# Graph network: one-hots stored by the GCN pass and loaded by two later passes

## The diff under test

The GCN pass keeps its fp32 one-hots in a ring of two groups, transposes them on TensorE, and ScalarE copies the transposes out and stores both forms in DRAM. In GATV2 and attention no one-hot is made, transposed or widened: SyncE loads transposes into four buffers, and one-hots into the two-group ring. The narrow path takes spans of 42 nodes for 48. Stores of window tables count on a semaphore of their own, so gathers wait for the gather table alone. TensorE waits for the loop features before the GATV2 pass.

```diff
+WIN_STORES = {GAT1: 2, GAT2: 2, GATV2: NB, ATTN: NB}
+NARROW_NODES = 42
+        kept_oh = dram("one_hots_kept", (GROUPS * P, GT * NARROW_NODES))
+        kept_t = dram("one_hots_t_kept", (GROUPS * 4 * NARROW_NODES, 4 * P))
+        def kept(path, q):
+            return path is NARROW and q in (GATV2, ATTN)
...
-        NARROW = Path(QT, 48, signal(
+        NARROW = Path(QT, NARROW_NODES, signal(
...
# SyncE, load_windows: one semaphore for windows; then, per quarter and per group
-                    sp.wait_ge(tab_stored.sem, tab_stored.at(q + 1, 0))
+                    sp.wait_ge(win_stored.sem, win_stored.at(q + 1, 0))
+                            if kept(path, q):
+                                sp.dma_start(turned(path, q, t)[:W, :], kept_t[bass.ds(gr.g * (4 * W) + t * W, W), :]).then_inc(
+                                    turned_in[t].sem, 16)
+                        if kept(path, q):
+                            if some(gr.g * 4 - 4):
+                                sp.wait_ge(agg_mm.sem, agg_mm.at(q, gr.g * 4 - 4))
+                            sp.dma_start(oh_sums[:, gr.par * GT:(gr.par + 1) * GT, :], kept_oh[...]).then_inc(
+                                bare_in[gr.par].sem, 16)
...
# TensorE, GCN pass, ahead of each quarter's sums
+                    def turn_bare(gr, u):
+                        pe.wait_ge(oh_made.sem, oh_made.at(q, gr.g * 8 + 2 * u + 1))
+                        for j in range(QT):
+                            last = tr((b_oht, b_feat)[u % 2][0:W, j * P:(j + 1) * P],
+                                      oh_sums[:, gr.par * GT + QT * u + j, :], ident)
+                        last.then_inc(bare_turned.sem, 1)
...
# TensorE, GATV2 and attention
-                        turn_one_hot(gr, 0)
+                        if not kept(path, q):
+                            turn_one_hot(gr, 0)
...
+                pe.wait_ge(loop_feats.sem, loop_feats.at(GATV2, NB))
                 softmax_pass(GATV2)
...
# ScalarE, GCN pass
+                def keep_one_hots(q):
+                    def body(gr, before):
+                        for u in range(4):
+                            act.wait_ge(bare_turned.sem, bare_turned.at(q, gr.g * 4 + u + 1))
+                            func(tq_sb[:W, u % 2, :], (b_oht, b_feat)[u % 2][:W, :], ACT.Copy).then_inc(bare_copied.sem, 1)
+                            act.wait_ge(bare_copied.sem, bare_copied.at(q, gr.g * 4 + u + 1))
+                            act.dma_start(kept_t[bass.ds(gr.g * (4 * W) + u * W, W), :], tq_sb[:W, u % 2, :]).then_inc(
+                                turned_out[u % 2].sem, 16)
+                        act.wait_ge(oh_made.sem, oh_made.at(q, gr.g * 8 + 7))
+                        act.dma_start(kept_oh[...], oh_sums[:, gr.par * GT:(gr.par + 1) * GT, :]).then_inc(bare_out[gr.par].sem, 16)
...
# VectorE, GATV2 and attention: no one-hots
-                        for t in range(4):
+                        for t in range(0 if kept(path, q) else 4):
```

More of the change, by code:

```diff
@@ L85 @@
 TABLES = {q: n for q, n in PARTS.items() if q != GCN}
-STORES = {GAT1: PARTS[GAT1] + 2, GAT2: PARTS[GAT2] + 2, GCN: NB, GATV2: 2 * NB, ATTN: 2 * NB}
+STORES = {GAT1: PARTS[GAT1], GAT2: PARTS[GAT2], GCN: NB, GATV2: NB, ATTN: NB}
+WIN_STORES = {GAT1: 2, GAT2: 2, GATV2: NB, ATTN: NB}
+NARROW_NODES = 42
 SPLIT = 12
@@ L232, in build @@
         oh_gcn = oh_mem[:, 0:2 * QT * P].rearrange("p (s e) -> p s e", s=2)
+        oh_sums = oh_mem[:, 2 * QT * P:2 * QT * P + 2 * GT * NARROW_NODES].rearrange("p (k n) -> p k n", n=NARROW_NODES)
         ohT_b = ohT[:, 0, :].bitcast(BF16).rearrange("p (s e) -> p s e", s=2)
@@ L286, in signal @@
             return Signal(sem(name), totals)
+        def kept(path, q):
+            return path is NARROW and q in (GATV2, ATTN)
         def turned(path, q, t):
-            if path is NARROW and q == GATV2:
+            if kept(path, q):
                 return ohT[:, t, :] if t < 2 else ering[:, t - 2, 0:4 * P]
@@ L295, in turned_before @@
         def turned_before(path, q, t):
-            return t - 3 if path is NARROW and q == GATV2 else t - 1
-        NARROW = Path(QT, 48, signal("accumulated_narrow", {**per_group(10), GCN: 8 * GROUPS}), 10, 8)
+            return t - 3 if kept(path, q) else t - 1
+        NARROW = Path(QT, NARROW_NODES, signal("accumulated_narrow", {**per_group(10), GCN: 8 * GROUPS}), 10, 8)
         WIDE = Path(1, P, signal("accumulated_wide", {**per_group(34), GCN: 32 * GROUPS}), 34, 32)
@@ L327, in build @@
         tab_stored = signal("table_stored", {q: 16 * n for q, n in STORES.items()})
+        win_stored = signal("windows_stored", {q: 16 * n for q, n in WIN_STORES.items()})
+        bare_turned = signal("bare_one_hot_transposed", {GCN: 4 * GROUPS})
+        bare_copied = signal("bare_one_hot_t_copied", {GCN: 4 * GROUPS})
+        turned_out = [signal(f"one_hot_t_kept{s}", {GCN: 32 * GROUPS}) for s in range(2)]
+        bare_out = [signal(f"one_hot_kept{a}", {GCN: 16 * GROUPS // 2}) for a in range(2)]
+        turned_in = [signal(f"one_hot_t_loaded{t}", per_group(16, (GATV2, ATTN))) for t in range(4)]
+        bare_in = [signal(f"one_hot_loaded{a}", {q: 16 * GROUPS // 2 for q in (GATV2, ATTN)}) for a in range(2)]
         loop_sum = signal("loop_features_added", {GATV2: 1})
@@ L457, in store, with store_windows @@
                         sp.dma_start(to, rows).then_inc(tab_stored.sem, 16)
+                    def store_windows(to, rows):
+                        sp.dma_start(to, rows).then_inc(win_stored.sem, 16)
                     if q in (GAT1, GAT2):
@@ L465, in store_tables @@
                                 sp.wait_ge(win_split.sem, win_split.at(q, 1))
-                                store(rows_in_dram(wtab[q], 0, SPLIT), wsplit[:, 0:SPLIT, :])
+                                store_windows(rows_in_dram(wtab[q], 0, SPLIT), wsplit[:, 0:SPLIT, :])
                         sp.wait_ge(win_split.sem, win_split.at(q, 2))
-                        store(rows_in_dram(wtab[q], SPLIT, NI), wsplit[:, SPLIT:NI, :])
+                        store_windows(rows_in_dram(wtab[q], SPLIT, NI), wsplit[:, SPLIT:NI, :])
                         return
@@ L477, in store_tables @@
                             store(rows_in_dram(gtab[q], i0, i1), kv_rows[:, i0:i1, :])
-                            store(rows_in_dram(wtab[q], i0, i1), q_rows[:, i0:i1, :])
+                            store_windows(rows_in_dram(wtab[q], i0, i1), q_rows[:, i0:i1, :])
                         else:
@@ L481, in store_tables @@
                         if q == GATV2:
-                            store(rows_in_dram(wtab[q], i0, i1), xr_rows[:, i0:i1, :])
+                            store_windows(rows_in_dram(wtab[q], i0, i1), xr_rows[:, i0:i1, :])
                 def windows(gr):
@@ L501, in load_windows @@
                         sp.wait_ge(loaded, 16 * LOADS)
-                    sp.wait_ge(tab_stored.sem, tab_stored.at(q + 1, 0))
+                    sp.wait_ge(win_stored.sem, win_stored.at(q + 1, 0))
+                    if kept(path, q):
+                        sp.wait_ge(hn_turned.sem, hn_turned.at(q, NB))
+                        for a in range(2):
+                            sp.wait_ge(turned_out[a].sem, turned_out[a].at(GCN + 1, 0))
+                            sp.wait_ge(bare_out[a].sem, bare_out[a].at(GCN + 1, 0))
                     def body(gr, before):
@@ L530, in body @@
                                 sp.dma_start(slot, wtab[q][bass.ds(starts[n], K), :]).then_inc(win_in[n].sem, 16)
+                        if kept(path, q):
+                            if some(gr.g * 4 - 4):
+                                sp.wait_ge(agg_mm.sem, agg_mm.at(q, gr.g * 4 - 4))
+                            sp.dma_start(oh_sums[:, gr.par * GT:(gr.par + 1) * GT, :],
+                                         kept_oh[bass.ds(gr.g * P, P), :].rearrange("p (k n) -> p k n", n=W)).then_inc(
+                                bare_in[gr.par].sem, 16)
                     each_group(sp, body)
@@ L721, in edge_features @@
                     def edge_features(gr, t):
-                        pe.wait_ge(oh_copied.sem, oh_copied.at(q, gr.g * 4 + t + 1))
+                        if kept(path, q):
+                            pe.wait_ge(turned_in[t].sem, turned_in[t].at(q, gr.g * 16 + 16))
+                        else:
+                            pe.wait_ge(oh_copied.sem, oh_copied.at(q, gr.g * 4 + t + 1))
                         if q == GATV2:
@@ L762, in aggregate @@
                             pe.wait_ge(wm_made.sem, wm_made.at(q, gr.g + 1))
-                        pe.wait_ge(oh_widened.sem, oh_widened.at(q, gr.g * 4 + u + 1))
+                        if kept(path, q):
+                            pe.wait_ge(bare_in[gr.par].sem, bare_in[gr.par].at(q, gr.half * 16 + 16))
+                        else:
+                            pe.wait_ge(oh_widened.sem, oh_widened.at(q, gr.g * 4 + u + 1))
```

(61 more changed lines are left out.)

## The computation

```python
deg_isqrt = jnp.maximum(segment_sum(ones, dst), 1.0) ** (-0.5)
x = x + gat(gat(h))                       # two edge passes, 4 heads
x = x + relu(segment_sum(norm[src]*hw[src]*edge_weight, dst)*norm + b)          # GCN
score = einsum(leaky_relu(xl[src] + xr[dst] + edge_attr @ We), att)             # GATV2
x = x + relu(graph_norm(segment_sum(softmax_by_dst(score) * xl[src], dst)))
score = einsum("edh,edh->eh", q[dst], k[src])                                   # attention
x = x + segment_sum(softmax_by_dst(score) * v[src], dst) @ Wo.T + bo
```

## The kernel as it stood

| what | value |
|---|---|
| profiled execution, and its span | 3264.89 us, 3263.1 us |
| PE, DVE, ACT, POOL busy | 2345.1, 1669.9, 553.4, 2078.6 us |
| gathers (L589) | 2080, mean 963 ns; 612.8 us of issue before 2010 of them |
| transposes of one-hots (L718) | 1664, 237.8 us of PE |
| four fp32 transposes of 128x128 (L891, at 3245.65) | 1.06 us |
| moved by DMA | 220.97 MB, mean 68 GB/s |

### Its profile

One profiled execution on the slowest core, in us unless ns is written; L12 is line 12 of the kernel. 1 busy time (PEld: TensorE's weight loads), 2 busy tenths in 40 slices (PEclk: granted clock), 3 DMA queues, 4 the chain that ended last, 5 costly groups with the idle time before them and its releaser, 6 DMA issues.

```text
span 3263.1 us, 56588 instructions
## 1 busy us (share of the span) xinstructions
PE 2345.1 (72%) x16095; PEld 2017.2 (62%) x16095; DVE 1669.9 (51%) x5229; ACT 553.4 (17%) x1463; POOL 2078.6 (64%) x2136
## 2 busy tenths in 40 slices
PE   2788888568888855555556576776766688888888
PEld 2666666556666644555555465665654577777777
DVE  5444444334444451222223778777785466656554
ACT  2222222112222220000001121111213111111111
POOL 3777777477777747777773666666652655555551
PEclk7555555555555555555555667677775555555555
DMA  3222222122222212222221222222220332222231
GB/s 113 55 54 54 55 54 54 33 54 54 54 54 54 54 36 84 78 78 78 78 78 45 86 71 75 68 76 68 71 58 30 121 87 81 82 86 85 85 86 41
DMA packets 134119, 220.97 MB, mean 68 GB/s; under 512 B 54254, under 2 KB 80301, under 8 KB 133788
## 3 DMA queue, kind: packets, MB, share of 16 engines
q0 software_dynamic: 73216, 165.41, 19.9%
q1 hardware_dynamic: 60828, 54.72, 5.6%
HBM read 204.86 MB, written 15.10 MB: 67 GB/s over the span
## 4 chain that ended last, share of the span: by engine, by line
POOL 33%; PE 27%; issue 20%; DVE 13%; DMA 2%; ACT 2%; DVEq 2%; SPq 0%; ACTq 0%; POOLq 0%
POOL gathered_rows L589 33%; PE bank L768 7%; PE bank L755 5%; DVE scores L1440 4%; PE bank L718 3%; PE bank L772 3%; PE bank L750 3%; PE bank L857 2%; DVE edge_features L1428 2%; DMA gathered_rows<-gather_table,src_index 2%; PE bank L701 1%; PE bank L862 1%; ACT one_hot_t L1062 1%; DVE running_max L1467 1%; DVE acc L1403 1%
## 5 line engine op out<-in xcount | busy, mean ns | idle before, releaser
L589 POOL DMA_INDIRECT gathered_rows<-gather_table,src_index x2080 | 2002.7, 963 | 930.4 <-issue 612.8
L768 PE MATMUL bank<-one_hot,messages 128*128 128x48 f32 x3328 | 759.5, 399 | 22.3 <-DVE acc L1403 14.0
L768 PEld LDWEIGHTS bank<-one_hot,messages 128*128 128x128 f32 x3328 | 700.4, 311 | 73.2 <-DVE acc L1403 50.8
L857 PE MATMUL bank<-one_hot,gathered_rows 128*128 128x48 f32 x832 | 201.4, 417 | 240.2 <-DMA gathered_rows<-gather_table,src_index 160.8
L718 PE MATMUL bank<-identity,one_hot 128*48 128x128 bf16 x1664 | 237.8, 302 | 148.6 <-DVE one_hot L1354 85.4
L857 PEld LDWEIGHTS bank<-one_hot,gathered_rows 128*128 128x128 f32 x832 | 185.3, 328 | 256.6 <-issue 211.7
L772 PE MATMUL bank<-one_hot,weights_and_max 128*9 128x48 f32 x3328 | 322.0, 268 | 0.0
L1062 ACT ACTIVATE one_hot_t<-bank 48x512 bf16<-48x512 bf16 (+1 forms) x364 | 214.0, 588 | 387.0 <-PE bank L718 385.7
L1383 DVE TENSOR_TENSOR messages<-gathered_rows,bank 128x512 f32<-128x512 f32 x416 | 270.4, 670 | 2.8 <-ACT weights_and_max L1076 2.8
L718 PEld LDWEIGHTS bank<-identity,one_hot 128*48 128x48 bf16 x1664 | 152.0, 141 | 188.1 <-issue 183.3
L772 PEld LDWEIGHTS bank<-one_hot,weights_and_max 128*9 128x9 f32 x3328 | 232.4, 120 | 36.1
(11 more groups left out here) (199 smaller groups left out, 2885.4 us busy)
## 6 DMA issues: line engine op xcount, KB each, us to landing
gathered_rows<-gather_table,src_index POOLq DMA_INDIRECT x2080
edge_attr_ring<-in_edge_attr_dram SPq DMA_DIRECT2D x26, 512.0 KB
one_hot_t<-in_edge_attr_t_dram SPq DMA_DIRECT2D x52, 128.0 KB
edge_attr_ring<-in_edge_attr_t_dram SPq DMA_DIRECT2D x52, 128.0 KB, 2.7
window_rows<-window_table SPq DMA_DIRECT2D x208, 1.1 KB, 1.7
window_rows<-window_table SPq DMA_DIRECT2D x104, 32.0 KB, 2.4
gather_table<-node_rows SPq DMA_DIRECT2D x16, 198.0 KB, 3.0
gather_table<-node_rows SPq DMA_DIRECT2D x12, 256.0 KB, 2.3
```

What stands on the lines that cost most here:

```text
L589: g.indirect_dma_start(vring[:, par * GT + k, 0:ROWF[q]], None, gtab[q][:, :], bass.IndirectOffsetOnAxis(ap=idx_all[:, gr * GT + k:gr * GT ...
L768: mm(sums_of(path, u, j, ZR)[0], msg[:, u % 2, j, :], oh_wide[:, u % 2, j * P:j * P + W], start=j == 0 or path is WIDE, stop=j == QT - 1 o ...
L857: mm(sums_of(path, u, j, ED)[0], vring[:, gr.par * GT + QT * u + j, 0:D], oh_gcn[:, u % 2, j * P:j * P + W], start=j == 0 or path is WIDE, ...
```

## Measured

Change in run time: -5.4%.

The changed kernel takes 3088.61 us (median of 4 runs, 3085.61 to 3089.82), against 3265.11 us for the kernel before, measured beside it: a ratio of 0.9459, with an interval of 0.9442 to 0.9475. The profiled execution spans 3088.0 us, 175.1 us less than before.

The account below looks back on a forecast made before the run. Gathers, some 20 us a group, were taken to pace both GAT passes and the GCN pass; only the slower GATV2 and attention would gain: 3266 - 100 - 65, about 3101 us, range 3060 to 3150.

Parts of the forecast that it names:

- Attention was forecast to save: Attention pass: about 4 us a group, or 100 us, leaving 22 us a group, still above the gathers' 20.
- an earlier first product: Attention, TensorE: with transposes loaded one group ahead, the first feature product starts near 2807.1, not 2809.75, 2.65 us earlier.
- two later transposes: Attention, TensorE: two later transposes of 0.55 us each leave the queue.
- fewer columns: Attention: six columns fewer give perhaps 0.2 us a group.
- GATV2 was forecast to save: GATV2, where VectorE's first add waits for the product: product finishes near 2120.4, saving about 2.7 us a group, 65 us.
- the added transposes, copies and stores: GCN pass: four fp32 transposes a quarter (about 0.9 us), copies and stores should hide in TensorE's 1.99 us idle; 5 us allowed.
- the remainder: Outside GATV2 and attention: 5 us allowed for the GCN pass, the same taken back from earlier GAT1 and GAT2 gather starts.
- The strongest way to slower: All three passes: 0.69 MB a group slows gathers to 1.6 us each, 25.6 us a group, about 3450 us; slower 0.05.

Follow-up runs that it names:

- run 958: Not a label of a run: in the changed kernel the gathers run (take) 958 ns each, against 963 in the kernel before.

## Looking back

### Why the prediction was right

The main cause: in GATV2 and attention each group of 16 edge tiles began with a string in which VectorE built one-hots, TensorE transposed them, ScalarE copied the transposes, and only then TensorE made the first product of destination features. Loading the stored transposes a group ahead takes the whole string off the path. With the string put back into the changed kernel in full (its products reading the loaded transposes all the same) it took 3260.7 us, against 3088.6 us without it and 3265.8 us for the kernel before. The parts, each put back on top of the one before it:

| put back into the changed kernel | total, us | step, us |
|---|---|---|
| nothing | 3088.6 | |
| VectorE's one-hots, read by nobody | 3091.3 | 2.7 |
| and TensorE's transposes, waiting for nobody | 3184.7 | 93.4 |
| and ScalarE's copies, with every wait of the string | 3260.7 | 76.0 |

The first total is from another set of runs than the other three; the kernel before took 3265.1 us in that set and 3265.8 in theirs. So rather more than half is the transposes' time in TensorE's queue (with what the products lose that they split), the rest is waiting for VectorE and ScalarE, and VectorE's one-hot work by itself is not clear of the spread of the runs, about 4 us for one kernel.

- Attention was forecast to save about 4 us a group: 2.65 us by an earlier first product, two later transposes of 0.55 us each, and 0.2 us by fewer columns. It saved 4.07 us (25.88 to 21.82), 101.7 us over 25 groups against 100 forecast. The first product moved from 2.98 us behind the last weight product to 0.13 us, 2.85 us earlier. The span of 42 by itself is worth 0.16 us a group.
- GATV2 was forecast to save about 2.7 us a group, 65 us in all. It saved 2.66 us (23.77 to 21.11), 66.6 us. That the first product and not VectorE's building of one-hots held the group also stands: with the building put back alone GATV2 took 21.18 us a group, with the transposes too 22.70, and with the waits 23.79.
- In the GCN pass the added transposes, copies and stores were expected to hide behind the gathers, with 5 us allowed. They hide: the four transposes of a quarter take 1.04 us, 107.8 us in the pass, and TensorE's wait for gathered rows in the pass fell from 160.8 to 69.1 us, which leaves 0.7 us a quarter. From the last score of the second GAT pass to GATV2's first gather (1809.3 us; 1810.6 before) it took 665.6 us against 664.4 before. In the three kernels with a part of the string or all of it put back, which have the same GCN pass, it took 664.4 to 664.7 us. So the GCN stage costs about a microsecond at most.
- The term that was mis-sized is the remainder, put at nothing: 5 us lost in the GCN pass against 5 us won by earlier gathers. In the profiled executions it came to a gain of 6.8 us. Of this 5.3 us lie between GATV2's first gather and its first score (39.4 to 34.1 us): the first group has the string at its head too, and the sum left out how much it costs there. With the whole string put back this stretch takes 39.6 us again. The rest is 2.5 us won by the end of GAT2, 1.2 us lost in the GCN stage, 0.6 us won before attention and 0.4 us lost at the end. None of these is clear of the spread: in the changed kernel and the three with a part of the string or all of it put back, which are the same up to there, the last score of GAT2 came between 1143.7 and 1147.3 us (1146.2 before). This and 3.3 us in the two passes account for most of the 12 us between the 3101 us forecast and the 3088.6 us measured.
- The strongest way to slower was that storing and loading the one-hots slows the gathers to 1.6 us each, for 3450 us. Traffic did rise, from 79 to 111 GB/s in the GCN pass (1200 to 1640 us), yet the gathers run 958 ns each (963 before) with 0.3 us of issue, as before. The Trainium skill says in "Perfetto Trace Analysis", section "DMA Instruction — SWDGE (GPSIMD)", that the profile's end of such a gather is the end of descriptor generation and not of the data movement. So this mean alone would not show slower data; what does is that the GCN pass kept its pace and that TensorE waited no longer for rows than before (0.7 us a quarter, 1.5 before).

The page's busy shares would not have told this story. In attention (2600 to 3000 us) TensorE was busy 350.8 of 400 us before and 361.5 after, 88 and 90 per cent, while a group became 16 per cent shorter. The Trainium skill, at the head of "Perfetto Trace Analysis", calls matmul busy time a bad metric of how close a kernel is to its limit, since matmuls are pipelined; the trace agrees in that this share hardly moved. What told it was the one place in a group where the next product waits.

### What to carry to other kernels

Where a group begins with a string of small steps on three engines whose results depend only on inputs that are the same in every pass, make those results once in a stage that waits for something else, and load them a group ahead; here the stage with 17.9 MB of stores became about a microsecond longer at most, and the two passes that load twice that became 168 us shorter, loads included. Price such a change by two separate terms, the time of the removed work in the queue of the engine that paces the stage and the idle time that the string causes, and look where in the group the removed work stands: work at the head costs time even on an engine that idles at the end.

### What the runs showed that was not expected

TensorE idles over 4 us a group in GATV2, yet transposes that wait for nobody and that nobody reads made a group 1.52 us longer, since they stand ahead of the first two products, for which VectorE waits. VectorE is the opposite: 1.07 us of one-hots put back there cost 0.07 us a group, as they fill 1.10 us in which it had waited for ScalarE and for those products.

TensorE's granted clock in GATV2 (1900 to 2300 us) fell from 0.72 to 0.66 with the change, and is 0.72 again with the whole string back. The score transpose, which follows more than 4 us of idle time in all three, took 283 ns in the median before and 272 ns with the string back, but 394 ns after the change. That is the time of the lower of the two levels (1.2 and 2.4 GHz): in GAT2, with a granted clock of 0.50 of full speed, it takes 394 ns too. GATV2 became faster all the same, as VectorE and not these products paces the second half of the group: in the group at 2100 us VectorE has no idle time from 2107.9 to 2117.1 us. What a higher clock would give there was not tried.
